# A two-layer attention and mixture-of-experts kernel: one shared-expert tile moved behind the routed blocks, and one expert's weights requested later

**Trace summary.** The page is one execution under the profiler, slowest core; times in us unless marked ns, Lnnn a source line. Parts: engine busy times, 40 slices in busy tenths (PEclk is TensorE's granted clock), DMA queues, the critical chain, the costliest instruction groups (busy, mean ns, idle before and its releaser), DMA issues. The chain is left out here.

```text
span 1892.4 us, 27664 instructions
## 1 busy us (share of the span) xinstructions
PE 1738.1 (92%) x9014; PEld 1507.8 (80%) x9014; DVE 1154.8 (61%) x1769; ACT 862.4 (46%) x1411; POOL 787.0 (42%) x535
## 2 busy tenths in 40 slices
PE   7859999799999999978859999999879999999995
PEld 4548777699989999966637888888769998999994
DVE  2369997335538888855636555555433543888884
ACT  1233332223218999952223232323122322999994
POOL 0034342100346888850025353434310034788884
PEclk9969999899999999989979999999989999999998
DMA  8944642597783454439863212120069678344443
GB/s 260 258 151 155 213 162 78 179 286 265 242 279 79 79 107 80 80 55 332 251 174 106 101 54 101 57 99 28 23 226 269 248 267 255 73 79 79 79 80 45
DMA packets 187811, 285.41 MB, mean 151 GB/s; under 512 B 34690, under 2 KB 80386, under 8 KB 185346
## 3 DMA queue, kind: packets, MB, share of 16 engines
q1 hardware_dynamic: 120418, 191.24, 31.2%
q0 software_dynamic: 16480, 37.37, 11.0%
q10 hardware_dynamic: 50784, 55.19, 9.5%
HBM read 171.96 MB, written 111.26 MB: 150 GB/s over the span
## 5 line engine op out<-in xcount | busy, mean ns | idle before, releaser
L1747 POOL TENSOR_TENSOR m_gu_lo<-m_w_gu,m_gu_hi 128x704 fp32r<-128x704 f32 x162 | 283.3, 1749 | 321.2 <-ACT m_gu_hi L1475 320.6
L97 PE MATMUL m_gu_ps<-m_gu_hi,m_xT 128*128 128x352 f32 (+1 forms) x1136 | 379.8, 334 | 0.0
L98 PE MATMUL m_gu_ps<-m_gu_lo,m_xT 128*128 128x352 f32 (+1 forms) x1136 | 369.5, 325 | 0.0
L99 PE MATMUL m_gu_ps<-m_gu_hi,m_xT_lo 128*128 128x352 f32 (+1 forms) x1136 | 368.9, 325 | 0.0
L1475 ACT ACTIVATE m_gu_hi<-m_w_gu 128x704 fp32r (+1 forms) x322 | 254.6, 791 | 27.8 <-PE m_gu_ps L99 19.0
L1573 DVE TENSOR_TENSOR m_gu_lo<-m_w_gu,m_gu_hi 128x704 fp32r<-128x704 f32 x160 | 191.2, 1195 | 58.9 <-ACT m_gu_hi L1475 58.5
L97 PEld LDWEIGHTS m_gu_ps<-m_gu_hi,m_xT 128*128 128x128 f32 x1136 | 215.7, 190 | 5.6
L98 PEld LDWEIGHTS m_gu_ps<-m_gu_lo,m_xT 128*128 128x128 f32 x1136 | 215.7, 190 | 5.5
L99 PEld LDWEIGHTS m_gu_ps<-m_gu_hi,m_xT_lo 128*128 128x128 f32 x1136 | 215.0, 189 | 0.0
L97 PE MATMUL m_y_ps<-m_d_hi,m_hT 128*128 128x512 f32 x426 | 169.5, 398 | 12.3 <-DVE m_hT_lo L1591 12.3
L98 PE MATMUL m_y_ps<-m_d_lo,m_hT 128*128 128x512 f32 x426 | 168.0, 394 | 0.0
(11 more groups left out here) (189 smaller groups left out, 3489.2 us busy)
## 6 DMA issues: line engine op xcount, KB each, us to landing
m_w_gu<-in_gu SPq DMA_DIRECT2D x16, 1408.0 KB, 7.7
x<-all_y SPq DMA_DIRECT2D x80, 256.0 KB, 2.2
m_src<-sorted_rows ACTq DMA_DIRECT2D x78, 256.0 KB, 3.6
m_res<-x SPq DMA_DIRECT2D x64, 256.0 KB, 4.6
m_src<-xn ACTq DMA_DIRECT2D x60, 256.0 KB, 5.1
v<-p_v_st SPq DMA_DIRECT2D x56, 256.0 KB, 4.4
a<-p_a_st ACTq DMA_DIRECT2D x56, 256.0 KB, 5.7
a_raw<-a SPq DMA_DIRECT2D x28, 512.0 KB, 6.6
```

Of the source, the lines that this page charges most:

```text
L97: pe.matmul(out, hi_w, hi_x, start=start, stop=False)
L98: pe.matmul(out, hi_w, lo_x, start=False, stop=False)
L99: return pe.matmul(out, lo_w, hi_x, start=False, stop=stop)
L1747: pool.tensor_tensor(gu_lo[:, c, :, 0:F], raw_gu(e, c), gu_hi[:, c, :, 0:F].bitcast(F32), ALU.subtract).then_inc(s_gulo[0], 1)
```

**Timings so far.**

| what | value |
|---|---|
| median of 3 runs | 1896.01 us (1890.58 to 1896.13) |
| profiled execution | 1894.29 us, span 1892.4 us, granted clock 0.964 |
| busy share of PE / DVE / ACT / POOL | 92% / 61% / 46% / 42% |
| PE busy from 1700 to 1850 us (routed steps) | 150.0 of 150.0 us |
| steady step, from one group of hidden transposes to the next | 6.67 us |
| PE idle in the second feed-forward up to its last matmul, for named waits | 6.5 us |
| residual fetch `m_res<-x`, issue to landing, median | 4.6 us |
| store of a result tile, issue to landing, median | 2.2 us |
| last matmul / last scatter issue of the second layer | 1873.4 / 1881.8 us |
| last matmul / last scatter issue / first matmul of the next part, first layer | 839.7 / 846.2 / 853.5 us |

**Reference program.**

```python
# x: 2048 tokens x 512; per layer:
x = x + xattn(layernorm(x), ctx)
h = layernorm(x)
topk_w, topk_idx = top_k(softmax(h @ gate.T), 2)
combine = zeros(T, 8).at[arange(T)[:, None], topk_idx].add(topk_w)
gu = einsum('th,efh->tef', h, gate_up)                  # 8 experts, 352 wide
act = silu(gu[..., :352]) * gu[..., 352:]
y = einsum('tef,te,ehf->th', act, combine, down)
y = y + (silu(h @ sg.T) * (h @ su.T)) @ sd.T            # shared expert, 704 wide
x = x + y
```

**Patch.** The second half of the shared expert keeps 15 of its 16 tiles ahead of the routed blocks; the last tile becomes step 70, behind them. Its first-half result is stored in the output itself, the routed rows are added there, and the last step fetches the tile back after all scatters, adds its product and stores it. Its weights are loaded again, into slot 1. Routed blocks begin at step 31 in place of 32. The eighth expert's weights are asked for in steps 26 to 28 in place of 20 to 22; the notes are loaded in step 26 in place of 26 and 27; and four of six small operations on the notes go from VectorE to GpSimd.

```diff
@@ -1038,13 +1038,16 @@
 STEP_F = NT
-STEP_E = 2 * NT
-STEPS = STEP_E + MAX_BLOCKS
+LATE = 1
+STEP_E = 2 * NT - LATE
+STEP_L = STEP_E + MAX_BLOCKS
+STEPS = STEP_L + LATE
 RANK_STEP = NT + 1
 GL = E // 2
-LAST_V = MAX_BLOCKS + 1
+LAST_V = MAX_BLOCKS + 2
 REMOVED = -(2.0 ** 120)
 FIRST_SLOT, SECOND_SLOT = E - 1, E - 2
+LAST_SLOT = 1
...
@@ -1062,28 +1065,33 @@
         return 1
-    return n - STEP_E + 2 if STEP_E <= n < STEPS else None
+    return n - STEP_E + 2 if STEP_E <= n <= STEP_L else None
 
 
 def routed(n):
 
-    return STEP_E <= n < STEPS
+    return STEP_E <= n < STEP_L
 
 
 def tile_at(n):
 
-    return n % NT
+    return n % NT if n < STEP_E else n - STEP_L + NT - LATE
+
+
+def stores_of(n):
+
+    return sum(m % 2 == n % 2 and not routed(m) for m in range(n + 1))
 
 
 STAGE_AT = {RANK_STEP + 2: (3, 4), RANK_STEP + 3: (5, 6, 7), RANK_STEP + 4: (8, 9), RANK_STEP + 5: (10, 11, 12),
             RANK_STEP + 6: (13, 14), RANK_STEP + 7: (15,)}
 RESET_STEP = 4
-NOTES_AT = {RANK_STEP + 9: (0,), RANK_STEP + 10: (1, 2)}
+NOTES_AT = {RANK_STEP + 9: (0, 1, 2)}
 assert NOTE_BLOCKS * 3 == MAX_BLOCKS
 
 
 def feed_forward(nc, tag, x_in, x_mid, x_out, xn_d, gate_t, sorted_d, gu, dn, ident, s_ident, y, s_add, gate_sb, s_gatew,
-                 s_first, raw, ahead):
+                 s_first, raw, s_out, ahead):
...
@@ -1228,7 +1238,9 @@
 
-            return (s_y, n + 1) if n < STEP_E else (s_ye, n - STEP_E + 1)
+            if n < STEP_E:
+                return s_y, n + 1
+            return (s_ye, n - STEP_E + 1) if n < STEP_L else (s_y, STEP_E + n - STEP_L + 1)
...
@@ -1251,6 +1263,8 @@
                     return (FIRST_SLOT, SECOND_SLOT)[v]
+                if v == LAST_V:
+                    return LAST_SLOT
...
@@ -1269,6 +1283,8 @@
                 eng.wait_ge(s_experts, 48 * E + 16)
+            elif v == LAST_V and what == 0:
+                eng.wait_ge(s_last, 48)
...
@@ -1321,7 +1337,7 @@
                     sp.wait_ge(s_y, n + 1)
-                    sp.dma_start(row_tile(x_mid if n < STEP_F else x_out, tile_at(n)), y[:, n % 2]).then_inc(
+                    sp.dma_start(row_tile(x_mid if n < NT - LATE else x_out, tile_at(n)), y[:, n % 2]).then_inc(
...
@@ -1345,13 +1361,23 @@
                 step(n)
-            for par in range(2):
-                sp.wait_ge(s_store[par], 16 * NT)
             if ahead is not None:
 
                 for i in range(2):
                     sp.wait_ge(s_gulo[i], 2 * (NT + 2))
                 ahead(sp)
+            for i in range(2):
+                sp.wait_ge(s_gulo[i], 2 * (2 * NT + 2))
+            sp.dma_start(w_gu[:, LAST_SLOT], gu[E + 1]).then_inc(s_last, 16)
+            sp.wait_ge(s_dlo, FC * (2 * NT + 2))
+            load_down(sp, LAST_SLOT, s_last, E + 1)
+            sp.wait_ge(s_add, 16 * MAX_BLOCKS)
+            par, m = STEP_L % 2, tile_at(STEP_L)
+            sp.dma_start(res[:, par], row_tile(x_out, m)).then_inc(s_res[par], 16)
+            sp.wait_ge(s_y, STEP_E + 1)
+            sp.dma_start(row_tile(x_out, m), y[:, par]).then_inc(s_out, 16)
+            if ahead is None:
+                sp.wait_ge(s_out, 16)
...
@@ -1453,7 +1479,7 @@
 
-                late = n - RANK_STEP - 3
+                late = n - RANK_STEP - 9
...
@@ -1506,9 +1532,9 @@
                 if k == 0:
-                    act.wait_ge(s_weights, 1)
+                    act.wait_ge(s_weights, 4)
                 if k < 2:
-                    act.wait_ge(s_store[n % 2], 16 * NT)
+                    act.wait_ge(s_store[n % 2], 16 * stores_of(n - 2))
...
@@ -1678,21 +1704,17 @@
 
-            def row_weights():
+            def row_choices():
 
                 dve.wait_ge(s_notes, 48)
                 chain(dve.tensor_tensor(row_weight[:], sorted_notes[:, :, 0], block_code[:], ALU.is_equal))
-                chain(dve.tensor_tensor(row_weight[:], row_weight[:], sorted_notes[:, :, 1], ALU.mult))
-                chain(dve.tensor_tensor(block_code[:], sorted_notes[:, :, 0], block_code[:], ALU.not_equal))
-                chain(dve.tensor_tensor(block_code[:], block_code[:], sorted_notes[:, :, 2], ALU.mult))
-                chain(dve.tensor_tensor(row_weight[:], row_weight[:], block_code[:], ALU.add))
-                chain(dve.tensor_copy(row_token[:], sorted_notes[:, :, 3]))
-                dve.sem_inc(s_weights, 1)
+                dve.tensor_tensor(block_code[:], sorted_notes[:, :, 0], block_code[:], ALU.not_equal).then_inc(
+                    s_chosen, 1)
 
             def result(n):
-                dve.wait_ge(s_res[n % 2], 16 * (n // 2 + 1))
+                dve.wait_ge(s_res[n % 2], 16 * stores_of(n))
                 dve.wait_ge(s_d_used, FC * (n + 1))
-                after(dve, s_store[n % 2], 16 * (n // 2))
+                after(dve, s_store[n % 2], 16 * (stores_of(n) - 1))
...
@@ -1730,10 +1752,10 @@
                     route_weights()
-                if n < STEP_E:
+                if not routed(n):
                     result(n)
                 if n == STEP_E - 3:
-                    row_weights()
+                    row_choices()
...
@@ -1787,22 +1809,30 @@
                 pool.indirect_dma_start(out=x_out, out_offset=bass.IndirectOffsetOnAxis(
-                    ap=row_token[:, k:k + 1], axis=0), in_=y[:, k % 2], in_offset=None, compute_op=ALU.add).then_inc(
+                    ap=row_token[:, k:k + 1], axis=0), in_=y[:, (STEP_E + k) % 2], in_offset=None, compute_op=ALU.add).then_inc(
                         s_add, 16)
 
-            for k in range(MAX_BLOCKS):
+            def row_weights():
+
+                step = Chain(pool, s_weights)
+                pool.wait_ge(s_chosen, 1)
+                step(pool.tensor_tensor(row_weight[:], row_weight[:], sorted_notes[:, :, 1], ALU.mult))
+                step(pool.tensor_tensor(block_code[:], block_code[:], sorted_notes[:, :, 2], ALU.mult))
+                step(pool.tensor_tensor(row_weight[:], row_weight[:], block_code[:], ALU.add))
+                step(pool.tensor_copy(row_token[:], sorted_notes[:, :, 3]))
+
+            for k in range(MAX_BLOCKS + LATE):
+                gu_low(k + 2)
+                if k == 0:
+                    row_weights()
                 if k == 3:
-                    pool.wait_ge(s_weights, 1)
                     pool.wait_ge(s_spare, 16)
-                    for par in range(2):
-                        pool.wait_ge(s_store[par], 16 * NT)
-                gu_low(k + 2)
+                    for n in (STEP_E - 2, STEP_E - 1):
+                        pool.wait_ge(s_store[n % 2], 16 * stores_of(n))
                 if k >= 3:
                     add_rows(k - 3)
-            for k in range(MAX_BLOCKS - 3, MAX_BLOCKS):
+            for k in range(MAX_BLOCKS + LATE - 3, MAX_BLOCKS):
                 add_rows(k)
-            if ahead is None:
-                pool.wait_ge(s_add, 16 * MAX_BLOCKS)
...
@@ -1850,7 +1881,7 @@
                         if layer == 1:
-                            sp.wait_ge(s_add[0], 16 * MAX_BLOCKS)
+                            sp.wait_ge(s_out[0], 16)
...
@@ -1873,7 +1904,7 @@
                              w("gu"), w("dn"), ident, s_ident, y, s_add[layer], gate_sb, s_gatew,
-                             s_first, raw, None if layer else lambda sp: load_group(
+                             s_first, raw, s_out[layer], None if layer else lambda sp: load_group(
...
```

More of the change, by code:

```diff
@@ L1174, in feed_forward @@
         s_notes = sem("notes")
+        s_chosen = sem("chosen")
         s_weights = sem("weights")
         s_spare = sem("spare")
+        s_last = sem("last")
         s_rawgu = sem("rawgu")
@@ L1825, in program @@
         s_add = [sem(f"add{i}") for i in range(2)]
+        s_out = [sem(f"out{i}") for i in range(2)]
         gk_pair = [sb("gq", [P, 1]), sb("gk", [P, 1])]
```

**After the run.** New time over old: 1.0026, so close to no change.

The changed kernel takes 1897.78 us, median of 16 runs (1894.37 to 1903.43), against 1893.99 us for the kernel before in 16 runs (1884.56 to 1897.55). The ratio is 1.0026, 95% interval 1.0016 to 1.0036: slower, by 3 to 7 us, a small loss but clear of the noise. The two profiled executions alone hide it, since their spans differ by only 0.3 us. The stretches have to be compared one by one.

The account below looks back on a forecast made before the run. TensorE was taken to bound both feed-forwards, at 6.7 us of matmuls per step. Turns and tails summed to -1 + 1.5 + 1 + 2, some 3 us slower, shaded to 2: 1898 us, range 1887 to 1907.

Parts of the forecast that it names:

- The sum behind the forecast: Both layers' turns and tails: -1 + 1.5 + 1 + 2, some 3 us slower, shaded to 2.
- the turns: Passage from shared to routed steps: 0 to 2 us won in the second layer, 1 to 2 lost in the first.
- the tails: Behind the last routed block: 0 to 2 us lost in the second layer, 2 us lost in the first.
- the 2.1 MB of the eighth expert: Weights loaded during the scatter: cost it about 6 us at 365 GB/s; asked for later, it ends near 1586 to 1588.
- the block's last instruction in the first layer: End of the first feed-forward: near 848.4 us instead of 846.2, so 2 us lost.
- two places where TensorE has idle time to win: In the feed-forwards, only the turn from shared to routed steps and the tail have idle TensorE to win.

**Why the prediction was right, and by which errors.**

The forecast was 1898 us, 2 us above the 1896.01 us then known for the kernel before, with a difference within 0.3% as the likeliest. Measured were 1897.78 us against 1893.99, a ratio of 1.0026. The sum behind the forecast did not come true: it had +0.5 us at the turns (from shared to routed steps), +3 us at the tails (behind the last routed block) and nothing else, and the traces have +7.8 us at the turns, -11.4 at the tails and +7.1 at three steps that the sum leaves out. That the errors cancel is luck, and so is the match to 0.2 us, since the kernel before measured 2 us less in 16 runs than in the first three.

**The main cause.** Moving a tile behind the routed blocks changes no matmul (1738 us of TensorE time in both). It takes 6.67 us of work away from the stretch that covers the scatter of the rows sorted by expert, and the two turns lose 7.8 us more; and it needs 2.1 MB of weights a second time, whose load slows steps 63 to 65 by 7.1 us. Against that, the tile fills time behind the last scatters, 11.4 us in the two tails. With the second load left out alone the kernel took 1891.84 us, ratio 0.9991 (0.9977 to 1.0005): without the load the change is a draw. With the routed rows read from where no scatter is needed, the load kept, it took 1890.54 us, ratio 0.9981 (0.9966 to 0.9995): the wait for the scatter is worth as much.

**The turn: mechanism right, size too small, and in the second layer the wrong sign.** The steps are marked here by TensorE's transposes of `hidden`, one group per step, 6.67 us apart where nothing stalls. The prediction said that ScalarE would meet its wait for the scatter one step earlier, near 1578.5 us, that the scatter would end at 1586 to 1588, and that the next hidden transposes would start at 1588 to 1590: 0 to 2 us won in the second layer, 1 to 2 lost in the first. ScalarE was there at 1578.35, the scatter ended at 1589.3 and the transposes started at 1591.6; the layers lost 4.2 and 3.6 us. Two sizes were off. First, the 2.1 MB of the eighth expert were priced at the bandwidth of the busiest window, 6 us of scatter. The request moved late alone, without the moved tile, shortened the scatter by 3.5 and 1.6 us, and the turns by 1.3 each, which is within the spread of single traces. In the second layer GpSimd waited only 20.4 us for staged tiles during the scatter (16.7 with the late request); the rest of the 62.5 us from its first to its last issue is its own issuing and what goes with it, which did not shrink. Second, the stall does not end with one gap: in the second layer step 29 still took 8.8 us, with TensorE's granted clock at 0.86 in that window for 0.91 before. In the first layer the gap was followed by a second one at step 30 (8.9 us), where the expert's weights, now asked for last, kept ScalarE waiting 6.1 us. With the fetch of the first block's rows taken off ScalarE the loss went from 9.3 and 10.3 only to 8.1 and 7.7 us, most of it moved to step 30, since ScalarE's next fetch waits for the same scatter. With no fetch waiting for it, 5.9 and 7.4 us stayed, near the 5.7 and 6.1 of the kernel before.

**The tail: wrong sign.** The prediction let the chain of adding scatters end 5.5 us earlier, added fetch, addition and store behind it (5.2 to 7.5 us), and compared these two; what passes between the last instruction and the next part, 7.2 us in the first layer, it left behind both kernels alike. It belongs to the end of GpSimd's work. In the kernel before with SyncE waiting for the last landing it stayed 7.0 us in the first layer, and the second layer ended 9.0 us after the start of the last issue instead of 12.1. In the changed kernel fetch, addition and store run inside it, and the next part begins 1.2 us after the store's issue. The rest of that step was right: one scatter fewer follows the last weight split, and the last issue starts 6.2 and 5.5 us after the last hidden transposes, before 11.4 and 11.9. Even the block's last instruction in the first layer, expected 2.2 us later, came 1.5 us later by the same mark; only what follows it was 6 us shorter.

**The second load: missing.** The prediction named two places where TensorE has idle time to win and asked what the change does there; it did not ask what the new 2.1 MB do in the routed steps, where TensorE had none to lose. These run at 6.67 us with ScalarE busy 48 and GpSimd 41 of 50 us, and where the load goes out one adding scatter takes 9.3 us to land in place of 5.3, so that ScalarE waits. Step 47 of the first layer (2.65 us) is something else: the next layer's context loads there in both kernels. A kernel without the moved tile, with only the weights asked for late, shows 1.8 us at its step 48, and the kernel before with its last wait moved to SyncE shows 4.0 us at steps 48 and 49; the kernel before shows none in its one profile. It is not counted to the change.

**What stays open.** The chain from the load to the stall (late landing, late split, GpSimd and VectorE on each other) is read from traces, where it stands beside two different loads, and is not broken link by link. The loss at the turns is read from one trace per kernel, and two traces with the same turns differ by 1.5 us in one layer. The step counts sum to +6.5 us in one pair of executions where the medians differ by 3.8; step 47 is 2.65 of that. What the 7 us at GpSimd's end are spent on is not shown.

**What to carry to other kernels.**

When work is moved to fill a gap, look at three places: the gap, the stretch that the work used to cover, and the bytes that it needs again in the stretch between. In each, ask what slack the busiest chain has, and price a transfer that competes with a chain of small transfers by what the chain waits for and not by bandwidth. Where a part ends some time after its last instruction, find which engine's end it is before calling it fixed; work of other engines can run beside it, as 6 us of it did here.

**What the runs showed of the hardware.**

- After the end of GpSimd's last accumulating indirect DMA issue some 7 us pass before the part ends (7.2 before, 7.0 with SyncE waiting beside it), while with a plain store of SyncE as the last act, and GpSimd's last issue over 6 us before, it is 1.2 us, in all five traces of the moved tile.
- An adding scatter of 128 rows of 2 KB lands 5.3 us (median) after its issue; where each waits for the one before, they start 5.3 to 6.2 us apart, only just under the 6.67 us of a step. Beside a 1.4 MB weight load one took 9.3 us to land.
- A weight split of VectorE (two SBUF inputs, 128x704) took 0.88 us alone, 1.38 us where it began 0.6 us before the end of a split of GpSimd, and 3.80 us beside two of them; where both ran, it ended some 0.75 us behind GpSimd's.
- The scatter of 16 staged tiles (32 issues) took 66.2 and 67.6 us with 2.1 MB of weights requested during it, 64.1 and 64.6 us with them requested later.
